# Full attention on TensorE: scores over each head's own 32 rows, and maxima in units of two heads by 512 keys

### What does this kernel compute?

```python
def _L1_attn_ref(x, Wq, bq, Wk, bk, Wv, bv, Wo, bo):
    ...
    q = _rope(proj(Wq, bq))
    k = _rope(proj(Wk, bk))
    v = proj(Wv, bv)
    scores = jnp.einsum('bhqd,bhkd->bhqk', q, k) / jnp.sqrt(jnp.asarray(HEAD_DIM, dtype=x.dtype))
    attn = jax.nn.softmax(scores, axis=-1)
    ctx = jnp.einsum('bhqk,bhkd->bhqd', attn, v)
    ctx = ctx.transpose(0, 2, 1, 3).reshape(B, T, D_MODEL)
    return ctx @ Wo + bo
```

### Which lines change?

Both kinds of score matmuls now take only the 32 partitions of their head, of the shared keys and queries; the padded copies and their semaphore are gone, and the keys have two buffers in their place. A maximum unit is now two heads by 512 keys, its two matmuls on different strips and in different banks; VectorE's reduction gives two maxima of half the keys, and one more operation for each group joins the halves. The first maximum unit of a group waits for the keys themselves, and VectorE writes keys once the scores of the group that used the buffer are done.

```diff
@@ -898,25 +898,34 @@
     xnb = sb("a1_xnb", [P, S])
     rope, rolled = sb("a1_rope", [P, 2, 2, CH]), sb("a1_rolled", [P, 2, S])
     hi = sb("a1_hi", [P, 2, S], F32R)
-    qs, ks, qm = sb("a1_qs", [P, S], F32R), sb("a1_ks", [P, S], F32R), sb("a1_qm", [P, 2, S], F32R)
-    padded = sb("a1_padded", [P, 2, GH, S], F32R)
+    qs, ks, qm = sb("a1_qs", [P, S], F32R), sb("a1_ks", [P, 2, S], F32R), sb("a1_qm", [P, 2, S], F32R)
     vaug = sb("a1_vaug", [P, TB, NH, SH])
-    negmax, placed = sb("a1_negmax", [P, 2, QT, GH]), sb("a1_placed", [P, QT, P])
+    halfmax, negmax = sb("a1_halfmax", [P, 2, QT, GH, NQC]), sb("a1_negmax", [P, QT, GH])
+    placed = sb("a1_placed", [P, QT, P])
     NPB = 8
     probT, rinv, ctx = sb("a1_probT", [P, NPB, CH]), sb("a1_rinv", [P, 4, GH]), sb("a1_ctx", [P, QT, D])
     summed_sb, ctxT = sb("a1_summed_sb", [P, 2, CH]), sb("a1_ctxT", [P, S])
 
     xnb_ready, ring_full, ring_free = sem("a1_xnb_ready"), sem("a1_ring_full"), sem("a1_ring_free")
     rope_step, rolled_ready, hi_ready, v_zeroed = sem("a1_rope_step"), sem("a1_rolled_ready"), sem("a1_hi_ready"), sem("a1_v_zeroed")
-    v_ready, padded_ready, scored, exped = sem("a1_v_ready"), sem("a1_padded_ready"), sem("a1_scored"), sem("a1_exped")
+    v_ready, max_joined, scored, exped = sem("a1_v_ready"), sem("a1_max_joined"), sem("a1_scored"), sem("a1_exped")
     weighted, summed_kept, recip_ready = sem("a1_weighted"), sem("a1_summed_kept"), sem("a1_recip_ready")
     ctx_ready, max_high, placed_ready = sem("a1_ctx_ready"), sem("a1_max_high"), sem("a1_placed_ready")
     SUMS = ps[:, 7, :]
+    NMAX = QT * NQC * 2
+
+    def strip_rows(i):
+
+        return slice(i * SH, (i + 1) * SH)
+
+    def max_of(n):
+
+        return n // (2 * NQC), n // 2 % NQC, n % 2
 
 
     def first_units():
         return ([("rotate", 0, kind, c) for kind in range(2) for c in range(NQC)] + [("values", 0)]
-                + [("spread", 0, kind) for kind in range(2)] + [("max", 0, i, t) for i in range(GH) for t in range(QT)]
+                + [("spread", 0, kind) for kind in range(2)] + [("max", 0, n) for n in range(NMAX)]
                 + [("turn", 0)] + [("spread", 1, kind) for kind in range(2)])
 
@@ -933,9 +942,9 @@
             n = 0
             for s in range(1, 15):
                 for _ in range(3 if s in (2, 3, 4, 5) else 2):
-                    at[s].append(("max", k + 1, n // QT, n % QT))
+                    at[s].append(("max", k + 1, n))
                     n += 1
-            assert n == GH * QT
+            assert n == NMAX
             at[15].append(("turn", k + 1))
             if not (last and k == G - 2):
@@ -1041,12 +1050,15 @@
                                            start=True, stop=True)
                 return ins
 
-            def first_scores(at, b, k, i, t):
-                if t == 0:
-                    pe.wait_ge(padded_ready, ONE + (b * G + k) * GH + i + 1)
+            def first_scores(at, b, k, n):
+
+                t, c, pair = max_of(n)
+                if n == 0:
+                    pe.wait_ge(ring_free, ONE + at.strips)
                 banks = banks_of(at)
-                for c in range(NQC):
-                    ins = nc.tensor.matmul(banks[:, c, :], qs[:, t * P:(t + 1) * P], padded[:, k % 2, i, c * CH:(c + 1) * CH],
+                for j in range(2):
+                    rows = strip_rows(2 * pair + j)
+                    ins = nc.tensor.matmul(banks[:, j, :], qs[rows, t * P:(t + 1) * P], ks[rows, k % 2, c * CH:(c + 1) * CH],
                                            start=True, stop=True)
                 return ins
 
@@ -1094,8 +1106,9 @@
                 elif k or u >= 3:
                     pe.wait_ge(exped, ONE + (b * G + k) * NSCORE + u - 2)
                 qc, kt = step // TB, step % TB
-                nc.tensor.matmul(ps[:, 4 + (k * NSCORE + u) % 3, :], padded[:, k % 2, i, kt * P:(kt + 1) * P],
-                                 qm[:, k % 2, qc * CH:(qc + 1) * CH], start=True, stop=True).then_inc(scored, 1)
+                rows = strip_rows(i)
+                nc.tensor.matmul(ps[:, 4 + (k * NSCORE + u) % 3, :], ks[rows, k % 2, kt * P:(kt + 1) * P],
+                                 qm[rows, k % 2, qc * CH:(qc + 1) * CH], start=True, stop=True).then_inc(scored, 1)
 
...
@@ -1162,27 +1180,31 @@
             def spread_strips(at, b, k, kind):
                 if kind == 0:
                     dve.wait_ge(ring_free, ONE + at.before())
-                else:
-                    dve.wait_ge(padded_ready, ONE + (b * G + k) * GH)
+                elif k >= 2:
+                    dve.wait_ge(scored, ONE + (b * G + k - 1) * NSCORE)
                 banks = full(at)
                 dve.wait_ge(hi_ready, ONE + (b * G + k) * 2 + kind + 1)
 
                 nc.vector.scalar_tensor_tensor(
-                    (ks if kind else qs)[:], hi[:, kind, :].bitcast(F32), strip[:, 2 + kind:3 + kind],
+                    ks[:, k % 2, :] if kind else qs[:], hi[:, kind, :].bitcast(F32), strip[:, 2 + kind:3 + kind],
                     banks.rearrange("p a n -> p (a n)"), ALU.mult, ALU.add).then_inc(ring_free, 1)
 
-            def seek_max(at, b, k, i, t):
+            def seek_max(at, b, k, n):
+                t, c, pair = max_of(n)
                 banks = full(at)
-                nc.vector.tensor_reduce(negmax[:, k % 2, t, i:i + 1], banks.rearrange("p a n -> p (a n)"), AX.X, ALU.max,
+                nc.vector.tensor_reduce(halfmax[:, k % 2, t, 2 * pair:2 * pair + 2, c], banks, AX.X, ALU.max,
                                         negate=True).then_inc(ring_free, 1)
 
             def turn_max(at, b, k):
 
                 dve.wait_ge(ring_free, ONE + at.before())
+                nc.vector.tensor_tensor(negmax[:], halfmax[:, k % 2, :, :, 0], halfmax[:, k % 2, :, :, 1],
+                                        ALU.min).then_inc(max_joined, 1)
+                dve.wait_ge(max_joined, ONE + b * G + k + 1)
                 cols = placed[:].rearrange("p t (i r) -> p t i r", r=SH)
-                nc.vector.tensor_copy(cols[:, :, :, HI].bitcast(F32R), negmax[:, k % 2]).then_inc(max_high, 1)
+                nc.vector.tensor_copy(cols[:, :, :, HI].bitcast(F32R), negmax[:]).then_inc(max_high, 1)
                 dve.wait_ge(max_high, ONE + b * G + k + 1)
-                nc.vector.tensor_tensor(cols[:, :, :, LO], negmax[:, k % 2], cols[:, :, :, HI], ALU.subtract).then_inc(placed_ready, 1)
+                nc.vector.tensor_tensor(cols[:, :, :, LO], negmax[:], cols[:, :, :, HI], ALU.subtract).then_inc(placed_ready, 1)
                 banks = full(at)
                 if k:
                     dve.wait_ge(scored, ONE + (b * G + k - 1) * NSCORE)
-            def pad(keys, b, k, i):
-
-                act.wait_ge(ring_free, ONE + keys + 1)
-                nc.scalar.activation(padded[:, k % 2, i, :], ks[:].bitcast(F32), ACT.Copy,
-                                     scale=strip[:, 4 + i:5 + i]).then_inc(padded_ready, 1)
-
...
             def begin(at):
                 keep_high(at, first_units(), 0, 0)
-                for i in range(GH):
-                    pad(at.before() + first_units().index(("spread", 0, 1)), 0, 0, i)
                 keep_high(at, first_units(), 0, 1)
                 at.n += len(first_units())
 
             def phase(at, b, k, last=False):
                 units = sum(phase_units(k, last), [])
                 for u in range(NSCORE):
-                    step = u // GH
-                    if u % GH == 0 and 1 <= step <= GH and not (last and k == G - 1):
-                        pad(at.before() - 1, b, k + 1, step - 1)
                     if u == GH and k:
...
-    d["strip"] = np.stack([np.zeros(P, f), one, -q_low, one - k_low]
-                          + [(np.arange(P) // rows == i).astype(f) for i in range(GH)], 1)
+    d["strip"] = np.stack([np.zeros(P, f), one, -q_low, one - k_low], 1)
```

More of the change, by code:

```diff
@@ L1112, in phase @@
             def phase(at, b, k, last=False):
+                at.strips = at.before()
                 pe.wait_ge(ring_free, ONE + at.before() - (0 if last and k == G - 1 else 2))
@@ L1130, in end, with begin @@
                 fill(at, B - 1, LAST_UNITS)
-            program(pe, lambda at: fill(at, 0, first_units()), phase, end)
+            def begin(at):
+                at.strips = at.before() + first_units().index(("max", 0, 0))
+                fill(at, 0, first_units())
+            program(pe, begin, phase, end)
         @block.vector
@@ L1281 @@
     "router1": (D, E), "bo1": (P, D), "qkv1": (P, 5, D), "wo1": (P, D), "bias1": (P, 5),
-    "cos1": (P, S), "sin1": (P, S), "spread": (P, 2, G, P), "strip": (P, 4 + GH),
+    "cos1": (P, S), "sin1": (P, S), "spread": (P, 2, G, P), "strip": (P, 4),
     "up1": (P, E, F), "bup1": (P, E * FB), "down1": (P, E * FB, D), "bdown1": (1, E, D),
```

### What did one profiled run look like?

How to read it: one execution, slowest core, us unless ns; L and a number is a source line. 1 busy time by engine, 2 the same in 40 slices (tenths; PEclk the granted TensorE clock), 3 DMA queues, 4 the chain that set the end, 5 groups by cost and what they waited for, 6 DMA issues and landing times. The chain is left out here.

```text
span 2763.7 us, 44483 instructions
## 1 busy us (share of the span) xinstructions
PE 2346.3 (85%) x12896; PEld 1557.5 (56%) x12897; DVE 1569.3 (57%) x3313; ACT 1417.5 (51%) x3303; POOL 523.7 (19%) x560
## 2 busy tenths in 40 slices
PE   3899999999999988997238988898889888998792
PEld 3688877878878875665124444444444444443571
DVE  6566656666666652222457666666666666662232
ACT  1455555555555655554012655566556555667341
POOL 0323423323333311111740000100010000000114
PEclk9899999999999999999566999999999999999896
DMA  7000000000000001111200000000000000000212
GB/s 237 22 15 16 27 16 15 14 16 15 24 18 15 14 20 51 39 39 33 80 21 3 1 1 1 9 2 1 1 9 2 1 1 1 1 1 1 91 44 71
DMA packets 53949, 68.01 MB, mean 25 GB/s; under 512 B 9457, under 2 KB 43121, under 8 KB 53106
## 3 DMA queue, kind: packets, MB, share of 16 engines
q1 hardware_dynamic: 43762, 45.03, 5.1%
q0 software_dynamic: 9984, 20.47, 2.3%
HBM read 41.35 MB, written 24.12 MB: 24 GB/s over the span
## 5 line engine op out<-in xcount | busy, mean ns | idle before, releaser
L1266 ACT ACTIVATE a_probT<-ps 128x512 f32<-128x512 f32 x1024 | 563.4, 600 | 400.1 <-PE ps L1097 394.3
L1176 DVE TENSOR_REDUCE a_negmax<-ps 128x1 f32<-128x1024 f32 x512 | 601.2, 1219 | 141.6 <-PE ps L1049 134.7
L1097 PE MATMUL ps<-a_qm,a_padded 128*128 128x512 f32 x1024 | 405.2, 440 | 19.5 <-ACT a_probT L1266 19.5
L1049 PE MATMUL ps<-a_padded,a_qs 128*128 128x512 f32 x1024 | 363.6, 441 | 36.4 <-DVE a_negmax L1176 17.1
L1049 PEld LDWEIGHTS ps<-a_padded,a_qs 128*128 128x128 f32 x1024 | 185.7, 200 | 206.3 <-DVE a_negmax L1176 133.8
L1097 PEld LDWEIGHTS ps<-a_qm,a_padded 128*128 128x128 f32 x1024 | 185.4, 192 | 203.6 <-ACT a_probT L1266 159.3
L543 ACT ACTIVATE a_ctxT<-ps,bias 128x128 f32<-128x128 f32 x256 | 80.0, 364 | 411.0 <-PE ps L398 411.0
L1108 PE MATMUL ps<-a_probT,a_vaug 128*32 128x512 f32 x2048 | 283.3, 626 | 0.7 <-ACT a_probT L1266 0.7
L344 PE MATMUL ps<-a_xnb,a_w_qk 128*128 128x512 f32 x512 | 249.9, 612 | 19.7 <-DMA a_w_qk<-in_qkv 19.7
L390 PEld LDWEIGHTS ps<-a_v,a_probT 128*128 128x128 f32 x1920 | 240.5, 200 | 39.4 <-issue 32.3
L457 DVE CUSTOM_DVE_ANT_0 a_masked<-ps,mask 128x256 f32<-128x256 f32 (+1 forms) x512 | 177.8, 403 | 130.7 <-PE ps L366 130.7
(11 more groups left out here) (175 smaller groups left out, 3607.2 us busy)
## 6 DMA issues: line engine op xcount, KB each, us to landing
a_w_qk<-in_qkv SPq DMA_DIRECT2D x16, 512.0 KB, 3.6
e_xt<-rows_in SPq DMA_DIRECT2D x120, 64.0 KB, 1.8
rows_out<-e_y POOLq DMA_DIRECT2D x120, 64.0 KB, 1.8
rows_in<-n_zeros SPq DMA_DIRECT2D x1, 4864.0 KB, 29.7
up<-in_up SPq DMA_DIRECT2D x2, 2048.0 KB, 15.9
down<-in_down SPq DMA_DIRECT2D x2, 2048.0 KB, 8.0
rows_in<-n_zeros SPq DMA_DIRECT2D x1, 2816.0 KB, 37.5
x<-in_x SPq DMA_DIRECT2D x8, 256.0 KB, 4.8
```

The source lines that it names most:

```text
L1049: ins = nc.tensor.matmul(banks[:, c, :], qs[:, t * P:(t + 1) * P], padded[:, k % 2, i, c * CH:(c + 1) * CH], start=True, stop=True)
L1097: nc.tensor.matmul(ps[:, 4 + (k * NSCORE + u) % 3, :], padded[:, k % 2, i, kt * P:(kt + 1) * P], qm[:, k % 2, qc * CH:(qc + 1) * CH], star ...
L1176: nc.vector.tensor_reduce(negmax[:, k % 2, t, i:i + 1], banks.rearrange("p a n -> p (a n)"), AX.X, ALU.max, negate=True).then_inc(ring_fre ...
L1266: nc.scalar.activation(probT[:, u % NPB, :], ps[:, 4 + (k * NSCORE + u) % 3, :], ACT.Exp, scale=HD1 ** -0.5).then_inc(exped, 1)
```

### How long did it take before?

| | |
|---|---|
| Timed, median of 3 | 2762.14 us (2761.1 to 2763.81) |
| Profiled execution, span | 2763.7 us |
| PE busy | 2346.3 us (85%) |
| PEld busy | 1557.5 us (56%) |
| DVE busy | 1569.3 us (57%) |
| ACT busy | 1417.5 us (51%) |
| POOL busy | 523.7 us (19%) |

### Faster or slower?

Slower: a run takes 4.6% more time than it did.

The changed kernel took 2915.19 us, median of four runs (2869.56 to 2932.17), against 2761.62 us (2757.26 to 2763.81) before. The ratio is 1.0456, 95% interval [1.0388, 1.0523]; it leaves out the two runs with the lowest clock, of which the profiled one, 2925.95 us, is one. The four times stand in the order of TensorE's mean granted clock over the whole run: 2869.56 us at 0.833, 2904.43 at 0.816, 2925.95 at 0.807 and 2932.17 at 0.804.

What follows compares the result with a forecast made beforehand. TensorE was taken to limit most of a group's 16 steps. Savings of 90 us on steps and 15 us on waits, less 4 us for joining, made 2762 - 100, adjusted for replacement waits: 2672 us, range 2610 to 2772.

Steps and rivals of the forecast that it cites:

- neighbouring matmuls on different rows overlap: Score matmuls of full attention: if overlapping like the weighting's four heads, a maximum unit costs one slot instead of two.
- a step with two maxima falls from 3.04 us to 2.4 or 2.5: Full attention after its first stage: TensorE limits the 3.04 us step; after the change VectorE and ScalarE limit it.
- The saving on such steps, put at 90 us: Full attention: eleven such steps give about 6 us for each of 15 groups, 90 us.
- the padded copies lie in ScalarE's idle time: Four copies a group, 1.16 us each, lie mostly in ScalarE's idle time (44.19 busy of 66.00).
- the joining is small: One small vector operation more ahead of each turn of the maxima gives 4 us back.
- the 15 us for waits that fall away with the copies: Group starts: waiting for the first copy ends, about 1 us each, and four at the very start; 15 us.
- the clock of the groups stays at 0.97: TensorE's clock in full attention: 0.97 in the group before; the forecast sum counted no loss from a lower clock.
- 0.6 us less: TensorE in a step of full attention: eight score slots become about five through overlap, 0.6 us less.
- A fall of the clock: Strongest way to slower: 1.2 GHz in the loop, steps of 4 us or more, about 2900 us; slower 0.17.
- three quarters idle rows or the shorter work: Two possible reasons, in the loop, for TensorE's clock falling to 1.2 GHz; kernel then about 2900 us.

### Why was the prediction wrong?

The forecast was 2672 us, the measured time 2915 us. The main cause is TensorE's granted clock: over the groups of the full attention it fell from 0.97 to 0.68 of 2.4 GHz, because the score matmuls contract 32 rows each. With the 128-row contraction of padded keys put back, and the new unit, the joined maxima and the second key buffer kept, the clock was 0.96 and the kernel took 2787.39 us instead of 2915. With 32 rows the clock fell more often, and above all it stayed down longer: 41 stretches at 1.2 GHz of up to 75 us over the groups, against 14 of at most 7 us before and 13 of at most 7 us with the rows put back.

- That neighbouring matmuls on different rows overlap was right. Two scores of different heads started 0.01 us apart. The Trainium skill has this in TensorE: Matmul & The Clock Gate, Part 3: Packing small matmuls, the mechanism: tiles of different row groups run at once. The trace agrees.
- That a step with two maxima falls from 3.04 us to 2.4 or 2.5 was nearly right: 2.59 us at 2.4 GHz, with VectorE busy for 2.36 us of it. The saving on such steps, put at 90 us, was mis-sized even at a held clock: the program has ten of them in a group, not eleven, so it would have been 10 x 0.45 x 15 = 68 us, an estimate.
- That the padded copies lie in ScalarE's idle time was right: its busy time fell by 71 us while it waited longer. That the joining is small was right too: 0.19 us per group, some 3 us. But the 15 us for waits that fall away with the copies were not there: in the whole run before the change TensorE's matmuls waited for a copy twice, 3.8 and 1.5 us, and the first scores of the exponentials started 1495.8 - 1489.1 = 6.7 us earlier after it.
- The step that failed is the one that the sum took for granted: that the clock of the groups stays at 0.97. It was 0.68, and a step with two maxima took 4.13 us at 1.2 GHz, 1.09 us more than before, where the sum had 0.6 us less. A fall of the clock was given as the strongest way to slower, in nearly these numbers (a step of 4 us or more, 2900 us), but with a chance of 0.17. The rows of the kernel before spoke for more than that. In its first stage, at 0.55, TensorE was busy for 43.19 of 50 us, so a busy row was no sign of a high clock, and the group's 0.97 could rest on something that the change takes away.
- Two reasons had been given for a fall of the clock: "three quarters idle rows or the shorter work". That it stays down is the first. With the maximum unit put back to one head, so that its two matmuls can't overlap, TensorE was busy for 16.00 of 16.00 us at 0.50, the groups had 0.58 and the kernel took 3112.75 us. With an extra 32-row matmul in each unit the clock was 0.72 and the time 2956.45 us. With 128 rows for the exponentials' scores alone, TensorE at 2.4 GHz was nearly as busy as before the change (55.76 of 61.40 us against 53.59 of 58.00), and after a fall it was busy for 37.60 of 37.60 us at 0.50. None had its clock back. For the falls themselves the shorter work isn't ruled out: they come after TensorE has waited, before the change too, and in the changed kernel VectorE sets a step at 2.4 GHz, so that TensorE waits in it. The Trainium skill, TensorE: Matmul & The Clock Gate, Part 1, says under "What's actually happening" that the gate goes by "how busy the PE has been recently". The falls after waits agree with it. By the busy time that the profile shows, the long stretches at 1.2 GHz disagree: the measurement decides, and what the scores contract comes into it.
- The zeros do no harm: in a padded copy 96 of 128 rows are zero, and with it the clock is 0.96 or 0.97. What matters is that the instruction contracts them.
- Half a change is no way out. With all rows for the exponentials' scores only, the clock was 0.80 and the kernel took 2971.84 us; for the maximum units only, 0.80 and 3074.64 us. In both, each change between 32 and 128 contracted rows costs about 0.2 us at 2.4 GHz (0.43 us between starts against 0.23), so that a step took 3.38 us at 2.4 GHz in the first, against 3.04 before the change. The Trainium skill has the rule in TensorEngine Tiling (Array Packing), Key Properties: changing the tiling mode drains the engine. The trace agrees for this change of rows, with this price.

Not settled: what a group would take if the strips could be kept at 2.4 GHz throughout. A stretch of them ran at 1.00 from 1606 to 1620 us, so they don't lower the clock by themselves at once. In one fall of the changed kernel TensorE had stood for 1.23 us at the turning of the sums; the kernel before stood for 0.99 us at such a turning and kept 2.4 GHz, and for 2.06 us at another and lost it. Whether shorter waits would do was not tried. Nor do the runs tell whether it is the rows, or the array shape, or something that goes with both. And 128 rows alone don't bring the clock back either: in the first stage of the kernel before all scores contract 128 rows, TensorE waits for VectorE between them (0.18 to 0.28 us for every four from 1455 to 1487 us), and the clock is 0.55.

### What carries over to other kernels?

Before cutting a padded contraction to the rows that carry data, ask what TensorE's clock rests on: here the zero rows kept 2.4 GHz, which was worth 128 us, more than the 68 us, an estimate, that the overlap could have given at a held clock. Price such a change at both clock levels, and give the lower level a real chance wherever the trace has a stretch in which TensorE is busy and its clock low. If strips are used, use them for all neighbours, since each change between 32 and 128 rows among the scores cost 0.2 us, and look at the clock row and at an instruction that was not touched (here the weighting, 626 to 883 ns) before looking for waits.

### What did the runs show of the hardware that was not expected?

- TensorE can be busy without a gap for 16 us and stay at 1.2 GHz (two kernels with 32-row scores between 128-row weightings, one of them with an extra 128-row matmul in each unit).
- TensorE's clock falls after waits with 128-row scores as well, but is back within 7 us every time; with 32-row scores it stayed down for up to 75 us, and with 32-row scores for one of the two kinds for 37.60 us in which TensorE had no gap.
- In the kernel with maximum units of one head, TensorE's clock rose 24 times over the groups, each time within 6 us of the start of a 128-row matmul (a projection, the spreading or transposes), and never while only 32-row scores and weightings ran. With the extra 32-row matmul in each unit, only 31 of 61 rises came so.
- Maximum units of one head at a time had a lower clock (0.58) than units of two heads side by side (0.68), which do the same work sooner.
- The first kernel with an extra 128-row matmul ran its first group, 1500 to 1564 us, at 1.00, and most later ones at 0.50: the same instructions can run at either level, and four runs of the changed kernel spread over 63 us where the kernel before spreads over 7.
- A change between 32 and 128 contracted rows among the scores costs about 0.2 us at 2.4 GHz (0.43 us between starts against 0.23).
